# Rounded attention scores: four masked copies of the keys in place of four masked copies of the queries

**Trace summary.** One profiled execution on the slowest core, in us unless ns is written; L12 is line 12 of the kernel. 1 busy time (PEld: TensorE's weight loads), 2 busy tenths in 40 slices (PEclk: granted clock), 3 DMA queues, 4 the chain that ended last, 5 costly groups with the idle time before them and its releaser, 6 DMA issues. The chain is left out here.

```text
span 1781.0 us, 42746 instructions
## 1 busy us (share of the span) xinstructions
PE 1634.9 (92%) x16282; PEld 1345.7 (76%) x16282; DVE 974.7 (55%) x3352; ACT 897.2 (50%) x1370; POOL 677.3 (38%) x847
## 2 busy tenths in 40 slices
PE   4999979999759999999999999999999899995878
PEld 2776756666538988899999999999999756664666
DVE  2675635666756656445344354454454256666675
ACT  3776747767314343443444434444444377772543
POOL 2343333445344643445433544434535323221000
PEclk9998979999869999999999999999999889997899
DMA  4000000000020000010000100000000000000000
GB/s 160 3 3 3 3 13 14 8 8 2 1 83 1 2 1 0 1 54 1 1 0 1 54 1 1 1 1 1 1 1 0 19 13 14 7 1 1 12 13 24
DMA packets 18711, 23.57 MB, mean 13 GB/s; under 512 B 1648, under 2 KB 15472, under 8 KB 17520
## 3 DMA queue, kind: packets, MB, share of 16 engines
q1 hardware_dynamic: 18544, 21.28, 3.6%
HBM read 19.18 MB, written 2.10 MB: 12 GB/s over the span
## 5 line engine op out<-in xcount | busy, mean ns | idle before, releaser
L1225 ACT ACTIVATE moe_HT<-ps,moe_B 128x512 f32<-128x512 f32 x512 | 340.7, 692 | 369.2 <-PE ps L1142 368.6
L1155 PEld LDWEIGHTS ps<-moe_W,moe_HT 128*128 128x128 f32 x4096 | 476.5, 192 | 16.8 <-DVE moe_ACC L1320 7.4
L1155 PE MATMUL ps<-moe_W,moe_HT 128*128 128x128 f32 x4096 | 478.1, 275 | 5.3 <-DVE moe_ACC L1320 5.3
L1320 DVE SCALAR_TENSOR_TENSOR moe_ACC<-ps,moe_G,moe_ACC 128x128 f32<-128x128 f32 x384 | 108.0, 344 | 330.3 <-POOL moe_ACC L1401 201.2
L1140 PE MATMUL ps<-moe_XH,moe_WH 128*128 128x512 f32 x512 | 215.1, 420 | 0.0
L1391 POOL TENSOR_TENSOR moe_ACC<-Y,moe_SG 128x512 f32<-128x512 f32 x32 | 33.3, 1041 | 459.2 <-DVE moe_SG L1308 446.9
L1141 PE MATMUL ps<-moe_XH,moe_WL 128*128 128x512 f32 x512 | 203.4, 397 | 0.0
L1142 PE MATMUL ps<-moe_XL,moe_WH 128*128 128x512 f32 x512 | 202.6, 396 | 0.0
L710 DVE TENSOR_REDUCE negm_a<-ps 128x8 bf16<-128x1024 f32 x128 | 156.3, 1221 | 57.8 <-PE ps L365 54.5
L1401 POOL TENSOR_TENSOR moe_ACC<-moe_ACC,moe_TB 128x512 f32<-128x512 f32 x128 | 163.6, 1278 | 15.2 <-POOL moe_TB L1397 10.1
L626 ACT ACTIVATE PT_a<-ps 128x1024 f32<-128x1024 f32 x128 | 130.9, 1023 | 71.9 <-PE ps L407 68.7
(11 more groups left out here) (287 smaller groups left out, 3036.4 us busy)
## 6 DMA issues: line engine op xcount, KB each, us to landing
moe_W<-mw_d SPq DMA_DIRECT2D x6, 1024.0 KB, 5.8
w_first<-mw_d SPq DMA_DIRECT2D x2, 1024.0 KB, 6.1
CS_a<-ctx_d SPq DMA_DIRECT2D x8, 256.0 KB, 2.8
CS_b<-ctx_d SPq DMA_DIRECT2D x8, 256.0 KB, 2.7
out_d<-last_O SPq DMA_DIRECT2D x8, 256.0 KB, 2.2
moe_B<-mb_d SPq DMA_DIRECT2D x4, 256.0 KB, 7.1
rows<-rows_d SPq DMA_DIRECT2D x1, 896.0 KB, 6.7
const<-const_d SPq DMA_DIRECT2D x1, 670.0 KB, 4.0
```

What stands on the lines that cost most here:

```text
L1155: ins = pe.matmul(YB[:, e % 2, b * P:(b + 1) * P], HT[:, e % 2, c, b * P:(b + 1) * P], W2[:, l % 2, e, c, :], start=c == 0, stop=c == FC - 1)
L1225: act.activation(HT[:, e % 2, c, :], HB[:, c, :], ACT.Gelu, bias=B1[:, j:j + 1])\
L1320: ins = dve.scalar_tensor_tensor(out=seq(Y, g, b) if e == E - 1 else ACC[:, par, b:b + 1, :], in0=YB[:, e % 2, b * P:(b + 1) * P].unsqueez ...
```

**Timings so far.**

| what | value |
|---|---|
| median of three runs | 1785.79 us |
| profiled execution, its span | 1782.78 us, 1781.0 us |
| busy over the span: TensorE, VectorE, ScalarE, GpSimd | 92%, 55%, 50%, 38% |
| 20 to 180 us (causal attention): TensorE, ScalarE busy | 149.95, 106.44 of 160 us |
| 200 to 380 us (second attention): TensorE, ScalarE busy | 167.14, 119.39 of 180 us |
| 1490 to 1660 us (third attention): TensorE, ScalarE busy | 146.93, 110.65 of 170 us |
| exponential (L626), mean of one in 200 to 380 us | 1023 ns |
| copy of the weighed output (L612), mean of one in 200 to 380 us | 378 ns |

**Reference program.**

```python
q = jnp.einsum('bsm,hmd->bhsd', q_in, Wq) + bq[:, None, :]
k = jnp.einsum('bsm,hmd->bhsd', kv_in, Wk) + bk[:, None, :]
v = jnp.einsum('bsm,hmd->bhsd', kv_in, Wv) + bv[:, None, :]
scores = jnp.einsum('bhqd,bhkd->bhqk', q, k) / jnp.sqrt(jnp.asarray(H_DIM, q.dtype))
...
attn = jax.nn.softmax(scores, axis=-1)
o = jnp.einsum('bhqk,bhkd->bhqd', attn, v)
```

**Modification.** Queries stay unmasked in the rounded scores (`qF`, now kept for two groups), and the keys are copied four times with the other heads' rows zero (`KM`). One product of 32 rows by 512 columns for each row group then gives the rounded scores of its four heads, in place of four products of 128 columns each. The copies `QH` and `QL` remain, since the three products of the second forming use them. The new copies are made by ScalarE, and the query copies are moved by a unit.

```diff
-        qT=sb("qT", [P, GT], F32), qF=sb("qF", [P, GT], F32R), qD=sb("qD", [P, GT], F32),
+        qT=sb("qT", [P, GT], F32), qF=sb("qF", [P, 2, GT], F32R), qD=sb("qD", [P, GT], F32),
...
+        KM=sb("KM", [P, 2, 4, GT], F32R),
...
-        HEADS_AT = {1: 0, 3: 1, 4: 2, 5: 3}
-        LOWS_AT = {3: 0, 4: 1, 5: 2, 6: 3}
+        KEYS_AT = {3: (0, 1), 4: (2,), 5: (3,)}
+        HEADS_AT = {1: (0,), 4: (1,), 5: (2,), 6: (3,)}
+        LOWS_AT = {3: (0,), 4: (1,), 5: (2,), 6: (3,)}
...
                 if u == 0:
-                    pe.wait_ge(s.qh_ready, 4 * (G0 + g + 1))
-                    pe.wait_ge(s.k_read, G0 + g + 1)
+                    pe.wait_ge(s.q_ready, G0 + g + 1)
+                    pe.wait_ge(s.km_ready, 4 * (G0 + g + 1))
...
-            def rounded_scores(par, u, j):
+            def rounded_scores(par, u):
...
                 for r in range(2):
                     rows = head_rows(u, r)
-                    ins = pe.matmul(SA[:, r, j * P:(j + 1) * P], QH[rows, par, j, t], kH[rows, par, t],
-                                    start=not causal, stop=not causal or j == 3)
-                if j == 3:
-                    ins.then_inc(s.sa_done, 1)
+                    ins = pe.matmul(SA[:, r, :], qF[rows, par, t], KM[rows, par, :, t], start=not causal, stop=True)
+                ins.then_inc(s.sa_done, 1)
...
                 if u == 0:
-                    pe.wait_ge(s.ql_ready, G0 + g + 1)
+                    pe.wait_ge(s.k_read, G0 + g + 1)
+                    pe.wait_ge(s.qh_ready, 4 * (G0 + g + 1))
+                    pe.wait_ge(s.ql_ready, QL_SIGNALS * (G0 + g + 1))
...
-                    for j in range(4):
-                        rounded_scores(par1, u1, j)
+                    rounded_scores(par1, u1)
...
+            def key_heads(g, par, heads):
+                act.wait_ge(s.k_read, G0 + g + 1)
+                if some(U0 + UNITS * (g - 1)):
+                    act.wait_ge(s.max_done, U0 + UNITS * (g - 1))
+                for j in heads:
+                    act.activation(KM[:, par, j, :], kT[:, :], ACT.Copy, scale=K.head[:, j:j + 1])\
+                       .then_inc(s.km_ready, 1)
...
             q_bias(0, 0)
+            k_bias(0, 0)
+            key_heads(0, 0, range(4))
             q_heads(0, 0, range(4))
-            k_bias(0, 0)
             q_lows(0, 0, range(4))
...
+                    if u in KEYS_AT and not last:
+                        key_heads(g + 1, 1 - par, KEYS_AT[u])
                     if u in HEADS_AT and not last:
-                        q_heads(g + 1, 1 - par, (HEADS_AT[u],))
+                        q_heads(g + 1, 1 - par, HEADS_AT[u])
                     if u in LOWS_AT and not last:
-                        q_lows(g + 1, 1 - par, (LOWS_AT[u],))
+                        q_lows(g + 1, 1 - par, LOWS_AT[u])
```

More of the change, by code:

```diff
@@ L245, in attention @@
     ZEROED = 1 if ph < 2 else 2
+    QL_SIGNALS = 1
     HE = HD + 1
@@ L252, in attention @@
         QH, QL, kL, V, VE, negm, PT, OS = A.QH, A.QL, A.kL, A.V, A.VE, A.negm, A.PT, A.OS
-        qF, qD = A.qF, A.qD
+        qF, qD, KM = A.qF, A.qD, A.KM
         rden, On, OT, Z, Zn, tin, tout = A.rden, A.On, A.OT, A.Z, A.Zn, A.tin, A.tout
         LEAD = 4 if ff else 2
-        HEADS_AT = {1: 0, 3: 1, 4: 2, 5: 3}
-        LOWS_AT = {3: 0, 4: 1, 5: 2, 6: 3}
+        KEYS_AT = {3: (0, 1), 4: (2,), 5: (3,)}
+        HEADS_AT = {1: (0,), 4: (1,), 5: (2,), 6: (3,)}
+        LOWS_AT = {3: (0,), 4: (1,), 5: (2,), 6: (3,)}
         if ph == 0:
@@ L479, in _ @@
             begin_rounded(0, 0)
-            for j in range(4):
-                rounded_scores(0, 0, j)
+            rounded_scores(0, 0)
             def body(g, par, first, last):
@@ L577, in q_bias @@
                     act.wait_ge(s.qd_ready, G0 + g)
+                if some(U0 + UNITS * (g - 1)):
+                    act.wait_ge(s.max_done, U0 + UNITS * (g - 1))
                 act.activation(qT[:, :], MA, ACT.Identity, bias=bq)
-                act.activation(qF[:, :], MA, ACT.Identity, bias=bq).then_inc(s.q_ready, 1)
+                act.activation(qF[:, par, :], MA, ACT.Identity, bias=bq).then_inc(s.q_ready, 1)
             def k_bias(g, par):
@@ L887, in k_difference, with q_difference @@
                     .then_inc(s.kl_ready, 1)
-            def q_difference(g):
+            def q_difference(g, par):
                 pool.wait_ge(s.q_ready, G0 + g + 1)
@@ L892, in q_difference @@
                     pool.wait_ge(s.ql_ready, G0 + g)
-                pool.tensor_tensor(qD[:, :], qT[:, :], qF[:, :].bitcast(F32), ALU.subtract).then_inc(s.qd_ready, 1)
+                pool.tensor_tensor(qD[:, :], qT[:, :], qF[:, par, :].bitcast(F32), ALU.subtract).then_inc(s.qd_ready, 1)
             def ff_output(f):
@@ L940, in _ @@
                 short_root(pool, s.li, LI0 + 1, tin, K.eps, K.power)
-            q_difference(0)
+            q_difference(0, 0)
             k_difference(0, 0)
@@ L960, in body @@
                 if not last:
-                    q_difference(g + 1)
+                    q_difference(g + 1, 1 - par)
                     k_difference(g + 1, 1 - par)
@@ L1715, in _ @@
             over_groups(pool, NG, body)
-ATT_SEMS = ("zeroed qd_ready shifted ql_ready qh_ready kl_ready k_read c_transposed ct_ready x_transposed xt_ready "
+ATT_SEMS = ("zeroed km_ready qd_ready shifted ql_ready qh_ready kl_ready k_read c_transposed ct_ready x_transposed xt_ready "
             "q_done q_ready k_done "
```

**Predicted.** TensorE was taken to set the pace, ScalarE close behind. Third attention 6 us, the other two 0 and -1.5 us, and starts 8.6 us gave 13 us slower, less a little slack: 1797 us, range 1777 to 1812 us.

**Outcome.** Change in run time: +1.0%.

The kernel takes 1803.61 us after the change (1796.03 to 1804.44) and 1783.78 us before it (1781.16 to 1785.9): medians of five runs each, a ratio of 1.0104, with a 95% interval of 1.008 to 1.0128. It is slower by 19.8 us.

What follows compares the result with a forecast made beforehand.

Steps and rivals of the forecast that it cites:

- TensorE sets the pace and ScalarE is close behind: In the attention, TensorE is busy 86 to 94% of the stretches; the weighing already waited 0.21 us for ScalarE's exponential.
- a unit would lose 0.12 us of TensorE, 23 us in all: Six of eight small products leave each attention unit: 0.12 us less TensorE, 23 us over 192 units, if nothing gives it back.
- ScalarE would be over-full in units 3 to 6: Third attention: copies crowd these units, ScalarE needs 12.7 us against TensorE's 10.7 us and becomes the limit.
- a loss of 1.3 less a gain of 0.5: Third attention, per group: 1.3 us lost in units 3 to 6, 0.5 us won in the other four, 0.8 us net.
- The sum for the third attention's later groups: Third attention: 0.8 us lost a group, 6 us over seven groups.
- 0 and -1.5 us: Causal and second attention: masks and feed-forward fill TensorE longer, so changes of 0 and -1.5 us.
- each attention's start costs 2.9 us, 8.6 us in all: Each attention begins with an empty pipeline; its first product waits for four more copies, 2.9 us three times, 8.6 us.
- The sum: Whole kernel: 13 us slower, less a little for slack, 1797 us; chance of slower by over 0.3% is 0.61.
- The other side: About 1775 us if a unit saves 0.2 us and copies fit gaps in two attentions; faster by over 0.3%: chance 0.17.

**Why the kernel became slower, and how the prediction stood.**

The main cause is the four masked copies of the keys that ScalarE makes for every group. Added alone to the kernel before, with its eight small products kept and nothing reading the copies, they made it take 1800.1 us, 15.4 us more than the kernel before beside it (1784.7 us). The whole change costs 19.8 us. The two intervals overlap (1.0075 to 1.011 and 1.008 to 1.0128), so the times do not show that the rest has a cause of its own; the traces show one, the new order of ScalarE's copies at each start (below). By the traces, 13.3 us of the loss lie in the first groups of the three attentions, 2.6 us in all later groups, and 5.5 us between the second and the third attention (left open, below).

- **That TensorE sets the pace and ScalarE is close behind.** This held, and more than the prediction's 86 to 94%: its windows did not fit the attentions (the one from 200 us begins inside the causal attention, the one to 1660 us runs 45 us past the end of the third). From the first row maximum of each attention to its last, TensorE was busy 97.5, 95.9 and 97.3% before, and 94.9, 94.3 and 93.3% after. After the change it waited 0.90 us for ScalarE's copy of the output in a group of the second attention, a wait of 0.30 us at that place before.
- **That a unit would lose 0.12 us of TensorE, 23 us in all.** This is the step that failed. It was sized from the small products' end, 0.67 us after the first wide product's start, where their successor would end after 0.50 us. But the rounded scores use the 64 rows that the unit's three wide products (of 512 columns) leave free, and those three set the unit: the third begins 0.57 us after the first before and after, and a unit lasts 2.03 us before and after. The Trainium skill, in "TensorE: Matmul & The Clock Gate", section "Part 3: Packing small matmuls — row/col tiling", says that matmuls on different groups of rows run concurrently; the trace agrees, with starts at 278.05 and 278.06 us for the wide product and the rounded scores. What remains of the gain is 0.15 us a group in the second attention, 0.02 us a unit (57.19 to 56.89 us for two groups); at that rate in every unit it would be 4 us. In the traces all groups after the first together took 2.1 us less with the wide product than with the small ones and unread copies (1.4, 0.7 and 0.1 us in the three attentions), and 1.0 us less than before where the later key copies were left out.
- **That ScalarE would be over-full in units 3 to 6.** The mechanism was right: it runs there without a gap, and TensorE waits for it. Two groups of the third attention went from 47.50 to 48.55 us, 0.53 us a group where 0.8 was forecast as a loss of 1.3 less a gain of 0.5. With the later copies left out two groups took 47.61 us. Neither the loss nor the gain was as large as forecast, and the two errors offset each other. The sum for the third attention's later groups was 6 us, and 3.4 us came. For the causal and the second it was 0 and -1.5 us; 0.7 us less and no difference came. The 1.3 us was small by its own rows, too: 12.7 us of ScalarE against 11.2 us of TensorE makes 1.5 us. All later copies together cost 4.8 us: 1792.8 us with the first group's copies on VectorE, 1788.0 us with the later ones left out as well.
- **That each attention's start costs 2.9 us, 8.6 us in all, because the first product waits for four more copies.** The copies do delay the start, but not at the first product, and the size was low: the first groups took 3.20, 6.05 and 4.05 us more, 13.3 us in all. The first row maximum of the causal attention came 0.10 us later, so the first product, the rounded scores, hardly waited. TensorE stood at the first wide product, for the low query copies: 3.87, 4.21 and 4.21 us at the three starts, and not at all before. About half of that are the four key copies: added alone, they made this wait 1.8 to 2.1 us. The other half comes of the new order, which the prediction did not price at the starts: the query copies stand behind the keys there, and ScalarE stands 2.16 us for the key projection where it made query copies before. Only behind the key copies does this order cost much. With the order kept and the first group's key copies on VectorE, the wait was 0.15 to 0.61 us, and the kernel took 1792.8 us, 10.8 us less than with ScalarE making them. Some of what goes beyond these waits stands with TensorE's clock, below.
- **The sum.** 13 us less a little, 1797 us, against 1803.6 us measured; within the range. The way was right because the sum counted little of the 23 us: 0.5 us a group in the third attention, against 1.3 us lost there, and nothing or 1.5 us in the other two, where ScalarE was expected to take it back. So the step that failed moved the sum by little. That the total came near is in part luck: by the traces more was lost at the starts (13.3 us for 8.6), less in the later groups (2.6 us for 4.5), and 5.5 us between two attentions, which the sum did not have.
- **The other side.** 1775 us needed 0.2 us a unit. No run showed more than about 0.02 us.

Granted clock. At the start of the second attention TensorE's clock stood at half in both kernels and rose later after the change. From the windows of before and after:

```profile
254.00:266.00 12.00, 10.62 (x86) 8.22 (x86) 4.37 (x4) 5.49 (x9) 2.43 (x5) 0.58 0.08 23
266.00:278.00 12.00, 11.13 (x167) 6.91 (x166) 6.00 (x8) 10.33 (x16) 4.93 (x7) 1.00 0.00 1
```

```profile
254.00:266.00 12.00, 5.87 (x20) 3.05 (x19) 2.43 (x3) 8.72 (x14) 3.27 (x6) 0.50 0.00 0
266.00:278.00 12.00, 11.63 (x88) 6.84 (x86) 3.71 (x5) 6.40 (x9) 1.82 (x3) 0.66 0.08 23
```

TensorE was busy 5.87 of 12 us in the stretch from 254 us, 10.62 before. In the next stretch it was granted 0.66 of full speed on average, where before it had all of it; 0.50 is 1.2 GHz and 1.00 is 2.4 GHz. In finer windows it was 0.50 up to 264 us before, some 6 us after the first row maximum of that attention, and up to 274 us after the change, some 14 us after it. From the row maximum of the first unit to that of the second group it took 29.63 us there, 23.58 before, 27.69 with the unread copies, and 24.27 with the first copies on VectorE. At the start of the third attention it was 0.50 up to 1438 us before and up to 1454 us after the change, some 6 and 8 us after the first row maximum. At the first start the rows show 1.00 in both from 24 to 48 us, although the first wide product took 0.74 us before and 0.79 us after there, and 0.50 us later on; why is not shown. So the second and the third start also cost some of the clock. How much of the 10.8 us that is was not measured by itself.

Left open. From the last row maximum of the second attention to the first of the third it took 965.1 us before, 970.7 us after and 970.6 us with the unread copies, 969.1 us with the first copies on VectorE and 966.9 us with the later ones left out as well, though the change does nothing to the experts in between. TensorE's clock differs there: the same two products of the feed-forward took 1.10 us from 501.26 us before, and 2.04 us from 510.58 us after, where the granted clock was 1.00 (500 to 510 us) and 0.50 (510 to 520 us). That the copies bring this about is not shown. Nor is it shown why the kernel without later copies still stands 3.3 us above the one before. In the traces its first groups took 2.7 us longer. The copies by VectorE at its starts, which the first row maximum waits for, are the likeliest reason: at the first start four of them took 3.60 us.

**What to carry to other kernels.**

A product that runs beside longer ones on other rows of TensorE can shrink without the unit shrinking: compare when the last of the longer products begins, not when the small ones end. A copy for every group is paid for twice, in the stretch where its engine is already full and at each start, where little work hides it; and where copies queue on one engine, their order decides which wait they lengthen. An experiment that moves such copies makes new waits of its own (on an engine that the new maker slows, or on a copy that is now needed earlier), so leave them out or leave them unread instead.

**What the runs showed of the hardware that was not expected.**

VectorE's normalisation of 128 by 128 elements in SBUF had a median of 0.338 us in the third attention before and of 1.077 us once GpSimd made the key copies, at 1.042 us each. From the answers on the normalised tile, the kernel before and the one with the later copies on GpSimd (minimum, median and maximum in ns):

```profile
L188 DVE TENSOR_SCALAR XS_b<-X,ti_mv_b,ti_rs_b x32: 333/338/1048, 1417.9 to 1565.7; 128x128 f32<-128x128 f32 x16, 128x128 f32 x16
```

```profile
L188 DVE TENSOR_SCALAR XS_b<-X,ti_mv_b,ti_rs_b x32: 341/1077/1275, 1447.2 to 1617.5; 128x128 f32<-128x128 f32 x16, 128x128 f32 x16
```

Each of them lasted about as long as one GpSimd instruction. The Trainium skill, in "SBUF — State Buffer", section "SBUF: two separate sides", says that VectorE in some modes and GpSimd take a shared pair of ports for a whole instruction each, and that the other then waits. The trace agrees with that.
